# The last graph layer, the expert stage and the closing stage of a graph network written as one program per engine

## The chip, the cores and the metric

The kernel runs on one core of one Trainium2 chip. The metric is device time in microseconds (us). The kernel before took 4182.46 us, the median of 3 runs from 4177.61 to 4183.99.

The core has five instruction streams: TensorE (PE in the profile, with its weight loads as PEld), VectorE (DVE), ScalarE (ACT), GpSimd (POOL) and SyncE (SP). They meet through semaphores only. SP issues nearly all transfers here; POOL issues the indirect ones, whose row addresses come from a table.

## The reference, cut to what matters

The input is 6250 rows of 256 numbers and 200000 edges. The part that the change touches is the end:

```
x = x + gnn(layernorm(x)) + mix(layernorm(x))     # three graph layers; the mix is ready long before
xn = layernorm(x)
logits = xn @ gate_w + gate_b                      # 16 experts
topk_vals, topk_idx = top_k(logits, 2); topk_w = softmax(topk_vals)
h = relu(xn @ w1[e] + b1[e]); expert_out = h @ w2[e] + b2[e]
y = xn + topk_w[0] * expert_out[first] + topk_w[1] * expert_out[second]
out = x + (y - mean(y)) / sqrt(var(y) + 1e-5) * gamma + beta
```

## The kernel before, in words

The 6250 rows are 49 tiles of 128 rows (the last has 106). The program is a row of stages, and each stage is a block with one stream of instructions for each engine. A block ends with a meeting: every engine drains, they wait for each other, POOL clears the semaphores of the stage (`stage_semaphores`, line 99) and they wait once more. Three of these stages matter here.

**The last graph layer** (`gnn_layer`, line 1018, third call). PE multiplies a table of edge counts with the rows; DVE finishes the rows, normalises them and routes each to two experts. POOL sends each row to two places in a table in memory, `slot_rows`, sorted by expert, with indirect transfers (line 1362), 98 of them in the layer. When PE has made its last large product, SP loads the 32 halves of the expert weights (lines 1111 and 1114, 512 KB each), over the buffers that PE has just left. POOL ends with a wait until all its rows have landed; then comes the meeting.

**The expert stage** (`expert_stage`). The sorted rows are up to 113 tiles, each of one expert. SP loads `b1` and `beta`, and then for each tile its rows (`load`, line 1678) and `b2` (line 1683). Before its first row can be loaded, POOL has to fill the rows behind each expert's last one with a harmless row (`fill`, line 1708, 16 indirect transfers, four in flight); `load` waits for a count of the fills that have landed. PE turns the rows, multiplies with `w1`, turns the result, multiplies with `w2` (lines 1751, 1759, 1768, 1778); ACT and DVE take the results out; POOL sends the tile's results to their tokens (`send`, line 1725, 113 indirect transfers), each after the one before it has landed, and adds `beta` to one tile of `h` beside each of the first 49. POOL ends with a wait until all sends have landed; then comes the meeting.

**The closing stage** (`combine_stage`). SP issues six loads of pairs of rows, then the load of `gamma` (line 1907), then one load and one store for each tile. DVE waits for `gamma` before its first instruction. For tile t, ACT scales the second row (line 1938); DVE adds the first, scaled ("sum" below, line 1961), and takes the moments ("stats", line 1967, aggregated by line 1973, with the small constant added by line 1974); POOL raises the variance to the power -1/2 ("power", line 871); DVE makes the shift from mean and that power ("shift", line 1964); ACT normalises (line 1944); DVE multiplies with `gamma` ("scaled", line 1970); POOL adds `h` ("res", line 1930) and SP stores. The order on DVE is written out by hand. In one turn of its loop DVE works at three tiles: sum(t), shift(t-1), stats(t), scaled(t-2), aggregation and constant of t. POOL's turn is power(t), res(t-3).

Of the kernel before, what the change touches and what calls it, by code (L numbers as in the profile page):

```python
# [11 lines left out]
P = 128  # L12
# [1005 lines left out]
def gnn_layer(nc, mem, layer, g, f):  # L1018
# [4 lines left out]
    with ExitStack() as ctx:  # L1023
# [22 lines left out]
        if routed:  # L1046
# [17 lines left out]
            route_turn, tables_ready, tables_ps = sem("route_turn"), sem("tables_ready"), sem("tables_ps")  # L1064
            parts = lambda t, n: t[:].rearrange("p e m -> p (e m)")[:, 0:E * 2 * n].rearrange("p (e m) -> p e m", e=E)

        with nc.Block() as block:
            @block.sync
            def _(sp):
# [37 lines left out]
                if routed:  # L1107

                    sp.wait_ge(batch_done, BATCHES * (CHUNKS + 1))
                    for e in range(E):  # L1110
                        sp.dma_start(mem.w1[:, e, :, :], f["w1"][e].rearrange("(a p) f -> p a f", p=P)).then_inc(mem.weights_in, 16)
                        if e == E - 1:
                            sp.wait_ge(z_ps, 4 * CHUNKS + 1 + CREDIT)
                        sp.dma_start(mem.w2[:, e, :, :], f["w2"][e].rearrange("(a p) f -> p a f", p=P)).then_inc(mem.weights_in, 16)

            @block.tensor
            def _(pe):
# [158 lines left out]
                with pe.register(f"top_{layer}") as top:  # L1276
# [3 lines left out]
                    with pe.Else():  # L1280
                        everything(F32)

            @block.scalar
            def _(act):
# [57 lines left out]
                if routed:  # L1342
                    take_normal(CHUNKS - 1, 3)
                    take_normal(CHUNKS, 0)

            if routed:
                @block.gpsimd
                def _(pool):
# [38 lines left out]
                    for k in range(2):  # L1387
                        pool.wait_ge(sent[k], 16 * 8 * (CHUNKS // 2) + (32 if k == (CHUNKS - 1) % 2 else 0))

            @block.vector  # L1390
            def _(dve):
# [240 lines left out]
                if routed:  # L1632
# [4 lines left out]
                    tile_tables()  # L1637


def expert_stage(nc, mem, f):  # L1640


    with ExitStack() as ctx:
        sb = lambda n, s, d: ctx.enter_context(nc.sbuf_tensor(n, s, d))
        sem = ctx.enter_context(stage_semaphores(nc))
        bank, h = mem.bank, mem.h
        FT = FF // P
        b1_rows, b1T = sb("b1_rows", [E * FT, P], F32), sb("b1T", [P, E * FT], F32)
        xs, xT = sb("slot_x", [P, 4, ROW], F32), sb("slot_xT", [P, D], F32)
        hid, hT = sb("hidden", [P, FF], F32), sb("hidden_T", [P, 2, FT, P], F32)  # L1650
        base, y, to = sb("row_plus_b2", [P, 4, D], F32), sb("slot_y", [P, 4, D], F32), sb("slot_to", [P, 4], I32)
        no_row, beta = sb("no_row", [P, ROW], F32), sb("h_beta", [P, D], F32)
        x_in, base_in, y_out, filled = ([sem(f"{n}{j}") for j in range(4)] for n in ("slot_in", "b2_in", "slot_sent", "rows_filled"))
        flipped, xT_ready, hid_ps, hid_ready, hid_flip_a, hid_flip_b, hT_ready, y_ps, y_ready = (
            sem(n) for n in ("slot_flipped", "slot_xT_ready", "hid_ps", "hid_ready", "hid_flip_a", "hid_flip_b", "hT_ready_e", "y_ps", "y_ready"))
        b1_flipped, b1_ready, hid_last, rows_ready, no_row_set = (sem(n) for n in ("b1_flipped", "b1_ready", "hT_dve", "last_rows_filled", "no_row_set"))
        gates_own, b1_in, beta_in, exp_out, base_ready, base_own, turn = (
            sem(n) for n in ("gates_own", "b1_in", "beta_in", "exp_out", "base_ready", "slot_to_ready", "send_turn"))
        load_v = mem.slot_rows.rearrange("(t p) d -> t p d", p=P)
        PEEL = 8  # L1660

        def run(eng, body):
            four_steps(eng, -2, XT, PEEL, body)

        def expert_of(eng, u):
            return eng.value_load(mem.tile_expert[0:1, bass.ds(u.value(), 1)], min_val=0, max_val=E - 1)

        with nc.Block() as block:
            @block.sync
            def _(sp):  # L1670
                def load(u):

                    rows_of = sp.value_load(mem.tile_need[0:1, bass.ds(u.value(), 1)], min_val=1, max_val=E)
                    at = sp.value_load(mem.tile_row[0:1, bass.ds(u.value(), 1)], min_val=0, max_val=E * REGION // P - 1)
                    after(sp, flipped, u + -3)
                    after(sp, base_ready, u + -3)
                    sp.wait_ge(rows_ready, rows_of)
                    sp.dma_start(xs[:, u.slot(4), :], load_v[at]).then_inc(x_in[u.slot(4)], 16)

                def load_b2(u):  # L1680
                    e = expert_of(sp, u)
                    after(sp, y_ready, u + -3)
                    sp.dma_start(base[:, u.slot(4), :], f["b2"][bass.ds(e, 1), :].rearrange("o d -> (o d)").partition_broadcast(P)).then_inc(base_in[u.slot(4)], 16)

                sp.dma_start(b1_rows[:], f["b1"].rearrange("e (a p) -> (e a) p", p=P)).then_inc(b1_in, 16)
                sp.dma_start(beta[:], f["beta"].partition_broadcast(P)).then_inc(beta_in, 16)
                load(Count(None, 0))
                load_b2(Count(None, 0))
                load(Count(None, 1))

                def step(t):
# [390 lines left out]
```

## Time and profile before

| what | us |
|---|---|
| median of 3 runs | 4182.46 |
| the profiled execution, whole | 4181.54 |
| its span, first to last instruction | 4179.7 |
| PE busy in the span | 3413.7 |
| DVE busy | 2482.8 |
| POOL busy | 485.9 |

The span divides into the sorting and building of the tables (to 1466 us), the three graph layers (to 3550), the expert stage (to 4047) and the closing stage (to the end). Rows of the timeline give the start and the length of an instruction in us, then engine, line, operation, what it writes and reads, and in brackets for how long its engine sat idle before it and what ended that. Where a "q" follows an engine's name, the instruction is one of its sequencer (waits, drains, transfers issued).

### The profile page before, as it was taken

Reading aid. Unit: us, or ns where it says so; the run is one execution under the profiler, and the core shown is the slowest. Engines: PE = TensorE matmul, PEld = TensorE weight load, DVE = VectorE, ACT = ScalarE, POOL = GpSimd, SP = SyncE. Lnnn points to the kernel's source line nnn. Section 1 sums busy time; section 2 is a strip of 40 time slices with the busy share of each in tenths; the row PEclk is TensorE's granted clock in tenths of the full one; section 3 lists DMA queues with packets and bytes.
Section 4 is the critical chain, followed back from the end, with each engine's and each line's share of the span. In section 5 each row is a group of like instructions: output and inputs, shape, how many; then the busy total and the mean of one; then the engine's idle time right before and its main releaser. Section 6 shows DMA issues by size and latency. Waiting matters only on the chain. (4 is left out here: it accounts for less than half of the span.)

```text
span 4179.7 us, 67497 instructions
## 1 busy us (share of the span) xinstructions
PE 3413.7 (82%) x14978; PEld 2530.4 (61%) x14980; DVE 2482.8 (59%) x6458; ACT 1073.2 (26%) x2364; POOL 485.9 (12%) x512
## 2 busy tenths in 40 slices
PE   1878627776666679999989999999999995999950
PEld 0555414444333268888878888878888884666640
DVE  7997779999987687777761111123333333455547
ACT  0431103478999900000000000000000000222223
POOL 1530010000000000000000000000111112442225
PEclk6987559999999889999999999999999997999985
DMA  3000001245555467777767777768777777333334
GB/s 92 1 1 31 32 20 76 108 182 225 238 244 241 191 236 240 241 241 240 246 205 254 245 245 245 245 205 272 265 256 262 258 263 244 108 95 97 96 97 140
DMA packets 225859, 754.75 MB, mean 181 GB/s; under 512 B 27616, under 2 KB 104055, under 8 KB 224207
## 3 DMA queue, kind: packets, MB, share of 16 engines
q1 hardware_dynamic: 177492, 558.61, 41.2%
q10 hardware_dynamic: 36396, 163.77, 9.6%
q0 software_dynamic: 11856, 31.03, 2.0%
q8 instruction: 49, 0.80, 0.1%
q14 instruction: 66, 0.54, 0.0%
HBM read 552.44 MB, written 200.85 MB: 180 GB/s over the span
## 5 line engine op out<-in xcount | busy, mean ns | idle before, releaser
L1134 PE MATMUL psum<-counts_slot,h_hi 128*128 128x512 f32 x3456 | 1113.7, 403 | 33.2 <-DMA counts_slot<-counts 33.2
L1134 PE MATMUL psum<-counts_slot,h_lo 128*128 128x512 f32 x3456 | 1071.6, 391 | 0.0
L943 PE MATMUL psum<-hot_col,hot_lane 128*128 128x512 bf16 x2208 | 585.6, 403 | 249.0 <-DVE hot_col L918 166.7
L1134 PEld LDWEIGHTS psum<-counts_slot,h_lo 128*128 128x128 f32 x3456 | 651.3, 188 | 139.9
L1134 PEld LDWEIGHTS psum<-counts_slot,h_hi 128*128 128x128 f32 x3456 | 638.0, 189 | 156.2 <-issue 35.1
L943 PEld LDWEIGHTS psum<-hot_col,hot_lane 128*128 128x128 bf16 x2208 | 308.2, 145 | 526.7 <-issue 456.1
L918 DVE TENSOR_SCALAR hot_col<-iota_h,step_cols 128x512 bf16<-128x512 f16 x2208 | 606.0, 357 | 0.0
L1455 DVE TENSOR_TENSOR z<-psum,bn_rows 128x256 f32<-128x256 f32 x147 | 62.4, 425 | 820.7 <-PE psum L1163 819.2
L1440 DVE TENSOR_TENSOR bn_rows<-bn_rows,counts_slot 128x512 f32<-128x512 f32 (+1 forms) x612 | 404.1, 660 | 50.6 <-DVE bn_rows L1440 36.4
L968 ACT COPY bucket_tiles<-psum 128x512 f32<-128x512 f32 (+1 forms) x637 | 360.7, 566 | 193.9 <-POOLq L954 173.6
L971 ACT COPY psum<-zeros 128x512 f32<-128x512 f32 x636 | 382.7, 602 | 0.1
L1293 ACT COPY hT<-psum 128x256 f32<-128x256 f32 x147 | 54.8, 373 | 999.0 <-PE psum L1144 999.0
L1371 POOL IOTA score_int<- 128x16 int32 x1 | 0.1, 147 | 2183.1 <-POOLq L100 2183.1
L916 DVE TENSOR_TENSOR hot_lane<-step_lanes,iota_g 128x1024 bf16<-128x1024 f16 x276 | 192.4, 697 | 71.1 <-PE psum L943 70.4
L1759 PE MATMUL psum<-w,slot_xT 128*128 x452 | 214.8, 598 | 1.3 <-issue 0.6
L1778 PE MATMUL psum<-w,hidden_T 128*128 x904 | 213.8, 379 | 0.2 <-issue 0.2
L1836 DVE COPY hidden<-psum 128x512 f32<-128x512 f32 x113 | 78.1, 691 | 183.7 <-PE psum L1768 170.8
L1778 PEld LDWEIGHTS psum<-w,hidden_T 128*128 128x128 f32 x904 | 163.0, 190 | 18.0 <-issue 0.5
L1159 PE MATMUL psum<-wr,hT 128*128 128x256 f32 x588 | 153.8, 384 | 2.0 <-DVE z L1456 2.0
L1163 PE MATMUL psum<-wl,agg 128*128 128x256 f32 x588 | 152.1, 381 | 0.0
L1725 POOL DMA_INDIRECT token_out<-slot_y,slot_to x113 | 109.9, 973 | 313.6 <-DVE slot_y L1851 302.7
L1297 ACT COPY ffn_rows_T<-psum 128x256 f32<-128x256 f32 x49 | 18.3, 374 | 484.2 <-PE psum L1170 484.2
(324 smaller groups left out, 3676.1 us busy)
## 6 DMA issues: line engine op xcount, KB each, us to landing
counts_slot<-counts SPq DMA_DIRECT2D x576, 768.0 KB, 4.1
counts<-bucket_tiles ACTq DMA_DIRECT2D x180, 768.0 KB, 3.3
w<-in_L_ffn_w SPq DMA_DIRECT2D x32, 512.0 KB, 9.7
slot_x<-slot_rows SPq DMA_DIRECT2D x113, 129.0 KB, 2.2
row_plus_b<-in_L_ffn_b SPq DMA_DIRECT2D x113, 128.0 KB, 3.0
counts<-bucket_tiles ACTq DMA_DIRECT2D x12, 1024.0 KB, 3.9
token_rows<-token_out SPq DMA_DIRECT2D x48, 256.0 KB, 2.7
counts_slot_last<-counts SPq DMA_DIRECT2D x36, 256.0 KB, 2.7
```

What stands on the lines that cost most here:

```text
L916: nc.vector.tensor_tensor(hot_lane[:, j], each, iota_g[:], ALU.is_equal)
L918: nc.vector.tensor_scalar(hot_col[:, j, i, :], iota_h[:], mem.cols[:, bass.ds(g * GROUP + i, 1)], None, ALU.is_equal).then_inc(hots, 1)
L943: nc.tensor.matmul(mem.psum[:, bass.ds(bank, CHUNK)], hot_lane[:, j, :, i], hot_col[:, j, i, :], start=False, stop=False, skip_group_check ...
L968: nc.scalar.copy(out, mem.bank[t % BANKS][:, 0:out.shape[-1]]).then_inc(evicted, 1)
L971: nc.scalar.copy(mem.bank[(t - 1) % BANKS], mem.zeros[:]).then_inc(cleared, 1)
L1134: last = nc.tensor.matmul(sums_of[parity(n)][a][:, :], form(rows[:, s, a * P:(a + 1) * P]), form(cells), start=start, stop=stop)
L1159: nc.tensor.matmul(out[:, 0:D], hT[:, i % 2, a, :], wr[:, a, :], start=(a == 0), stop=(a == HALVES - 1))
L1163: last = nc.tensor.matmul(out[:, D:2 * D], agg[:, a, i * P:(i + 1) * P], wl[:, a, :], start=(a == 0), stop=(a == HALVES - 1))
L1440: last = nc.vector.tensor_tensor(to, to, part, ALU.add)
L1725: pool.indirect_dma_start(out=mem.token_out, out_offset=bass.IndirectOffsetOnAxis(ap=to[:, u.slot(4):u.slot(4) + 1], axis=0), in_=y[:, u.s ...
L1759: last = nc.tensor.matmul(bank[1][:, :], xT[:, a * P:(a + 1) * P], w1[:, e, a * FF:(a + 1) * FF], start=(a == 0), stop=(a == HALVES - 1))
L1778: last = nc.tensor.matmul(bank[4 + u.slot(2)][:, 0:D], hT[:, u.slot(2), k, :], w2[:, e, k * D:(k + 1) * D], start=(k == 0), stop=(k == FT ...
```

## The change

Layer, expert stage and closing stage become one block in the last layer. `expert_stage` and `combine_stage` turn into functions that return one program per engine, which the last layer's streams call at their ends. The two meetings between the three go away; what they ordered is now ordered by semaphores:

- SP, behind the weights, waits for the routing tables (`tables_ready`), issues `b1` and `beta`, then waits until the tables are written (`tables_done`) and all of the layer's rows have landed (`sent`), and goes on with the loads.
- POOL waits only for `tables_ready` before it starts the fills; the wait for its own sends is gone.
- In the closing part SP issues `gamma` first, then waits for the experts' last results (`token_rows`), then issues the six loads. POOL counts its additions of `beta` and waits for 49 of them, which are on its own stream.
- The buffers of the expert stage are placed behind the weights, over those of the layer; those of the closing part over the weights; `gamma` has a place of its own, behind the experts' buffers.
- In DVE's loop of the closing part, shift(t-1) stands behind scaled(t-2) and no longer ahead of stats(t).

One meeting is left, at the end of the kernel.

On SP, at the passage from the layer to the experts (`w` are the weights, `b_rows` is `b1`, `TENSOR_LOAD` and the `ISA` row behind it read a table entry into a register), before:

```order
L1114 DMA w<-in_L_ffn_w 128x4x256
L1067 UNCONDITIONAL_BRANCH
L1669 UNCONDITIONAL_BRANCH
L1685 DMA b_rows<-in_L_ffn_b 64x128
L1686 DMA h_beta<-in_L_ffn_beta 128x256
L1673 TENSOR_LOAD const_f
```

and now:

```order
L1119 DMA w<-in_L_ffn_w 128x4x256
L1692 DMA b_rows<-in_L_ffn_b 64x128
L1693 DMA h_beta<-in_L_ffn_beta 128x256
L1679 TENSOR_LOAD const_f
```

The two branches, between which the meeting lies, are gone; the transfers follow each other directly.

On POOL, at the passage from the experts to the closing part (`acc_mv` holds mean and power), before:

```order
L1725 DMA token_out<-slot_y,slot_to 12502x256 x4
L1668 UNCONDITIONAL_BRANCH
L99 ISA
L1919 UNCONDITIONAL_BRANCH
L871 TENSOR_TENSOR acc_mv<-acc_mv,minus_half 128x1 x4
L1930 TENSOR_TENSOR res<-acc_norm,h 128x256
```

and now:

```order
L1735 DMA token_out<-slot_y,slot_to 12502x256 x4
L871 TENSOR_TENSOR acc_mv<-acc_mv,minus_half 128x1 x4
L1933 TENSOR_TENSOR res<-acc_norm,h 128x256
```

The power of the closing part stands right behind the last sends; the clearing of semaphores (`L99`) is now only at the very end.

On DVE, one turn of the closing loop, before:

```order
L1961 SCALAR_TENSOR_TENSOR acc<-token_rows,gates,acc 128x256
L1964 SCALAR_TENSOR_TENSOR acc_shift<-acc_mv 128x1
L1967 BN_STATS acc_stats<-acc 128x6
L1970 TENSOR_TENSOR acc_norm<-acc_norm,ffn_gamma 128x256
L1973 BN_AGGR acc_mv<-acc_stats 128x2
L1974 TENSOR_SCALAR acc_mv<-acc_mv 128x1
```

and now:

```order
L1962 SCALAR_TENSOR_TENSOR acc<-token_rows,gates,acc 128x256
L1965 BN_STATS acc_stats<-acc 128x6
L1968 TENSOR_TENSOR acc_norm<-acc_norm,ffn_gamma 128x256
L1971 SCALAR_TENSOR_TENSOR acc_shift<-acc_mv 128x1
L1974 BN_AGGR acc_mv<-acc_stats 128x2
L1975 TENSOR_SCALAR acc_mv<-acc_mv 128x1
```

The shift has moved two places back, behind stats and scaled; nothing else in the turn differs.

The diff, cut to its core (the bodies of the two stages that only changed their indentation are left out):

```diff
-def gnn_layer(nc, mem, layer, g, f):
+def gnn_layer(nc, mem, layer, g, f, out):
...
+            ready = {"tables_ready": tables_ready, "tables_done": sem("tables_done"),
+                     "sent": [(sent[k], 16 * 8 * (CHUNKS // 2) + (32 if k == (CHUNKS - 1) % 2 else 0)) for k in range(2)]}
+            experts = expert_programs(nc, mem, f, new_sem, ready)
+            combine = combine_programs(nc, mem, f, out, new_sem, ready)
...
                         sp.dma_start(mem.w2[:, e, :, :], f["w2"][e].rearrange("(a p) f -> p a f", p=P)).then_inc(mem.weights_in, 16)
+                    experts["sync"](sp)
+                    combine["sync"](sp)
...
                     send(CHUNKS - 1, 5)
-                    for k in range(2):
-                        pool.wait_ge(sent[k], 16 * 8 * (CHUNKS // 2) + (32 if k == (CHUNKS - 1) % 2 else 0))
+                    experts["gpsimd"](pool)
+                    combine["gpsimd"](pool)
...
                     tile_tables()
-
-
-def expert_stage(nc, mem, f):
+                    dve.sem_inc(ready["tables_done"], 1)
+                    experts["vector"](dve)
+                    combine["vector"](dve)
+
+
+def expert_programs(nc, mem, f, sem, ready):
...
+        sp.wait_ge(ready["tables_ready"], 1)
+        sp.dma_start(b1_rows[:], f["b1"].rearrange("e (a p) -> (e a) p", p=P)).then_inc(b1_in, 16)
+        sp.dma_start(beta[:], f["beta"].partition_broadcast(P)).then_inc(beta_in, 16)
+        sp.wait_ge(ready["tables_done"], 1)
+        for k, n in ready["sent"]:
+            sp.wait_ge(k, n)
+        load(Count(None, 0))
+        load_b2(Count(None, 0))
+        load(Count(None, 1))
...
+    def gpsimd(pool):
+        pool.wait_ge(ready["tables_ready"], 1)
+        nc.gpsimd.memset(no_row[:], 0.0).then_inc(no_row_set, 1)
...
+    ready["token_rows"] = [(y_out[k], 16 * len(range(k, XT, 4))) for k in range(4)]
...
+def combine_programs(nc, mem, f, out, sem, ready):
...
+        sp.dma_start(gamma[:], f["gamma"].partition_broadcast(P)).then_inc(in_b, 16)
+        for k, n in ready["token_rows"]:
+            sp.wait_ge(k, n)
+        for t in range(DEEP):
+            load(t)
...
+    def gpsimd(pool):
+        pool.wait_ge(ready["beta_added"], TILES)
...
-                    if 0 <= u < TILES:
-                        dve.wait_ge(rstd_ready, u + 1)
-                        nc.vector.scalar_tensor_tensor(out=shift[:, u % 4:u % 4 + 1], in0=old[:, 0:1], scalar=-1.0, in1=old[:, 1:2], op0=ALU.mult, op1=ALU.mult).then_inc(moments, 1)
                     if t < TILES:
                         dve.wait_ge(summed, t + 1)
                         stats = chain.issue(nc.vector.bn_stats(st[:, t % 2, :], a))
                     if v >= 0:
                         dve.wait_ge(normed, v + 1)
                         nc.vector.tensor_tensor(b, b, gamma[:], ALU.mult).then_inc(scaled, 1)
+            if 0 <= u < TILES:
+                dve.wait_ge(rstd_ready, u + 1)
+                nc.vector.scalar_tensor_tensor(out=shift[:, u % 4:u % 4 + 1], in0=old[:, 0:1], scalar=-1.0, in1=old[:, 1:2], op0=ALU.mult, op1=ALU.mult).then_inc(moments, 1)
...
-        with ExitStack() as held:
-            held.enter_context(nc.sbuf_tensor("weights_held", [P, E * (HALVES * FF + FF // P * D)], F32))
-            expert_stage(nc, mem, f)
-        combine_stage(nc, mem, f, out)
```

## Rows read from the trace of the kernel before

**Rows 1.** Busy time by stretch: start:end, length, engines (instructions), PE clock, DMA share, GB/s

```profile
3536.00:3542.00 6.00, 0.00 (x0) 0.00 (x0) 0.00 (x0) 0.00 (x0) 0.00 (x0) 0.50 1.04 364
3570.00:4027.00 457.00, 456.23 (x2001) 315.84 (x2000) 243.76 (x670) 111.19 (x335) 144.97 (x161) 1.00 0.33 95
4062.00:4168.00 106.00, 0.00 (x0) 0.00 (x0) 85.56 (x261) 43.18 (x87) 61.14 (x87) 0.50 0.50 150
```

**Rows 2.** Timeline from the layer's last send to the experts' first product

```profile
3532.05 1.57 POOL L1362 DMA_INDIRECT slot_rows<-ffn_rows,ffn_where  x1 [0.30 <-issue]
...
3549.84 0.32 POOL L1701 MEMSET no_row<- 128x258 f32 x1 [16.22 <-POOLq L100]
...
3550.60 0.99 POOL L1708 DMA_INDIRECT slot_rows<-no_row,rows_beyond  x1 [0.28 <-POOL no_row L1703]
...
3554.72 0.36 SPq L1678 DMA_DIRECT2D slot_x<-slot_rows  x1
...
3562.24 3.78 PE L1759 MATMUL psum<-w,slot_xT 128*128 x4
```

**Rows 3.** Line 1067, end of the layer's block: min/median/max ns, first and last start

```profile
L1067 POOLq DRAIN  x3: 34/34/8073, 1467.0 to 3540.8; - x3
```

**Rows 4.** Transfers issued from 3500 to 3575 us: median us to landing

```profile
slot_rows<-no_row,rows_beyond POOLq DMA_INDIRECT x16, 3.8
slot_rows<-ffn_rows,ffn_where POOLq DMA_INDIRECT x10, 6.7
```

**Rows 5.** Line 1668, end of the expert block

```profile
L1668 POOLq DRAIN  x1: 9298/9298/9298, 4037.1 to 4037.1; - x1
```

**Rows 6.** Timeline from the experts' last send to the first sum

```profile
4034.53 0.96 POOL L1725 DMA_INDIRECT token_out<-slot_y,slot_to  x1 [2.32 <-DMA token_out<-slot_y,slot_to]
4047.31 2.71 SPq L1899 DMA_DIRECT2D token_rows<-token_out  x6
4049.94 0.51 ACT L1938 ACTIVATE acc<-token_rows,gates 128x256 f32<-128x256 f32 x1 [22.25 <-DMA token_rows<-token_out]
...
4054.05 0.48 DVE L1961 SCALAR_TENSOR_TENSOR acc<-token_rows,gates,acc 128x256 f32<-128x256 f32 x1 [22.48 <-DMA ffn_gamma<-in_L_ffn_gamma]
```

**Rows 7.** Timeline of one turn of the closing loop, DVE and POOL

```profile
4100.06 0.47 DVE L1961 SCALAR_TENSOR_TENSOR acc<-token_rows,gates,acc 128x256 f32<-128x256 f32 x1
4100.22 0.72 POOL L871 TENSOR_TENSOR acc_mv<-acc_mv,minus_half 128x1 f32<-128x1 f32 x1 [1.03 <-DVE acc_mv L1974]
4100.92 0.72 POOL L1930 TENSOR_TENSOR res<-acc_norm,h 128x256 f32<-128x256 f32 x1
4100.98 0.67 DVE L1964 SCALAR_TENSOR_TENSOR acc_shift<-acc_mv 128x1 f32<-128x1 f32 x1 [0.44 <-POOL acc_mv L871]
4101.58 0.41 DVE L1967 BATCH_NORM_STATS2 acc_stats<-acc 128x6 f32<-128x256 f32 x1
...
4101.91 0.40 DVE L1970 TENSOR_TENSOR acc_norm<-acc_norm,ffn_gamma 128x256 f32<-128x256 f32 x1
...
4102.24 0.17 DVE L1973 BATCH_NORM_AGGREGATE acc_mv<-acc_stats 128x2 f32<-128x6 f32 x1
...
4102.51 0.48 DVE L1961 SCALAR_TENSOR_TENSOR acc<-token_rows,gates,acc 128x256 f32<-128x256 f32 x1
```

**Rows 8.** The tiles acc_shift and acc_norm: ns min/median/max over the stage

```profile
L1964 DVE SCALAR_TENSOR_TENSOR acc_shift<-acc_mv x49: 159/671/676, 4056.3 to 4171.8; 128x1 f32<-128x1 f32 x49
...
L1970 DVE TENSOR_TENSOR acc_norm<-acc_norm,ffn_gamma x49: 401/402/534, 4058.4 to 4173.1; 128x256 f32<-128x256 f32 x49
L1930 POOL TENSOR_TENSOR res<-acc_norm,h x49: 713/718/978, 4061.8 to 4174.2; 128x256 f32<-128x256 f32 x49
```

**Rows 9.** Line 1895, end of the kernel

```profile
L1895 POOLq DRAIN  x1: 1286/1286/1286, 4173.7 to 4173.7; - x1
L1895 SPq COMPARE_BRANCH  x1: 38/38/38, 4178.8 to 4178.8; - x1
```

**Rows 10.** Page, costliest groups, a copy on DVE: busy us, mean ns, idle before

```profile
L1836 DVE COPY hidden<-psum 128x512 f32<-128x512 f32 x113 | 78.1, 691 | 183.7 <-PE psum L1768 170.8
```

More of the change, by code:

```diff
@@ L1281, in _ @@
                         everything(F32)
+                if routed:
+                    experts["tensor"](pe)
             @block.scalar
@@ L1344, in _ @@
                     take_normal(CHUNKS, 0)
+                    experts["scalar"](act)
+                    combine["scalar"](act)
             if routed:
@@ L2029, in program @@
         with ExitStack() as place:
-            mem.w1 = place.enter_context(nc.sbuf_tensor("w1", [P, E, HALVES, FF], F32))[:]
-            mem.w2 = place.enter_context(nc.sbuf_tensor("w2", [P, E, FF // P, D], F32))[:]
+            sbp = lambda n, s, d: place.enter_context(nc.sbuf_tensor(n, s, d))
+            mem.w1, mem.w2 = sbp("w1", [P, E, HALVES, FF], F32)[:], sbp("w2", [P, E, FF // P, D], F32)[:]
+            tiles_of = FF // P
+            mem.expert_buffers = [sbp("b1_rows", [E * tiles_of, P], F32), sbp("b1T", [P, E * tiles_of], F32), sbp("slot_x", [P, 4, ROW], F32), sbp("no_row", [P, ROW], F32),
+                                  sbp("h_beta", [P, D], F32), sbp("row_plus_b2", [P, 4, D], F32), sbp("slot_xT", [P, D], F32), sbp("hidden", [P, FF], F32),
+                                  sbp("hidden_T", [P, 2, tiles_of, P], F32), sbp("slot_y", [P, 4, D], F32), sbp("slot_to", [P, 4], I32)]
+            gamma = sbp("ffn_gamma", [P, D], F32)
+        with ExitStack() as place:
+            sbp = lambda n, s, d: place.enter_context(nc.sbuf_tensor(n, s, d))
+            mem.deep = 6
+            mem.combine_buffers = [gamma, sbp("token_rows", [P, mem.deep, 2, D], F32)] + [sbp(n, [P, 4, D], F32) for n in ("acc", "acc_norm", "res")] \
+                + [sbp("acc_stats", [P, 2, 6], F32), sbp("acc_mv", [P, 4, 2], F32), sbp("acc_shift", [P, 4], F32)]
         with ExitStack() as mid:
@@ L2037, in program @@
             for layer in range(LAYERS):
-                gnn_layer(nc, mem, layer, {k: a["L0_gnn_" + k] for k in ("Wl", "Wr", "gamma", "b", "rmean", "beta")}, f)
-        with ExitStack() as held:
-            held.enter_context(nc.sbuf_tensor("weights_held", [P, E * (HALVES * FF + FF // P * D)], F32))
-            expert_stage(nc, mem, f)
-        combine_stage(nc, mem, f, out)
+                gnn_layer(nc, mem, layer, {k: a["L0_gnn_" + k] for k in ("Wl", "Wr", "gamma", "b", "rmean", "beta")}, f, out)
 INPUTS = ["x", "src", "dst"] + ["L0_gnn_" + k for k in ("mask_embed", "Wl", "Wr", "b", "gamma", "beta", "rmean", "rvar")] \
```

518 lines of the change are left out of this document (242 added, 276 removed).

## The prediction

> **What bounds the kernel now.** I read the busy time by stretch first, to see which stretches have an engine at its limit and which have none [rows 1]. In the expert stage PE is busy 456.23 of 457 us at a granted clock of 1.00, that is 2.4 GHz: nothing that the change does off PE can shorten that. In the last 106 us of the closing stage no engine is full (DVE 85.56, POOL 61.14) and the DMA share is a half: there a chain through several engines sets the time. The timeline around the two passages comes next, then the sequencers' drains at the blocks' ends, since a passage in which nobody is busy has to be explained by waits.
>
> First passage: POOL issues its last row transfer at 3532.05, done at 3533.62; the first tile is loaded at 3554.72 and the first expert product starts at 3562.24 [rows 2]. POOL's drain starts at 3540.8, when its rows have landed (its wait stands ahead of the drain), and lasts 8.07 us [rows 3]. Second passage: the last send starts at 4034.53, the first load of the closing stage at 4047.31, the first sum at 4054.05, which waits for `gamma` although ACT could have handed it its operand at 4049.94 + 0.51 = 4050.45 [rows 6]. POOL's drain takes 4037.1 to 4046.4, 9.30 us [rows 5]. So the meetings are nearly all POOL's drain after indirect transfers; the same line's other drains, in blocks without such transfers, take 34 ns [rows 3].
>
> Closing loop: a turn takes 4102.51 - 4100.06 = 2.45 us [rows 7]; check: 261 DVE instructions at six to a turn are 43.5 turns in 106 us, 2.44 each [rows 1]. The turn's chain is constant, power, shift, stats, scaled, aggregation, constant. The shift is one element per lane, 0.16 us at its shortest, but 0.67 as a rule [rows 8]: it starts 0.06 after res and ends when res ends [rows 7]. DVE's shift is held off while POOL's res reads.
>
> **The change, part by part.** All terms are made against the profiled execution: 4181.54 us, of which 4179.7 is the span; it lies 0.9 below the median of 4182.46.
>
> *First meeting gone.* POOL goes on to the fills at 3533.62. Memset to first fill was 3550.60 - 3549.84 = 0.76, so the first fill starts at 3534.4. It meets the last weights: from 3536 to 3542 the engines of DMA move 364 GB/s at a share of 1.04 [rows 1]. The row transfers issued in that crowd landed after 6.7 us, the fills after 3.8 [rows 4]; I take 6.7, the row of the same moment, and the fill lands at 3541.1. By 3.8 it would be 3538.2, and then SP's own wait for the rows, over by 3540.8, would be last. Behind either, SP still reads two table entries: with about 1.0 us for these the first load goes at 3541.9 instead of 3554.72. That is 12.8 us; I enter **12.5**, with 9 (a fill that lands 3 us later still, since four fills now take turns with weights) and 14 (nothing beside the rows' landing) as ends. The rest follows the first load as before: PE's start needs `b1`, which now queues behind the weights and lands with them at 3542 to 3543.5, and the weights themselves; both are there before the first product, at 3562.24 - 12.5 = 3549.7. The fills themselves, 16 of about 1.3 us, begin 16 us earlier and are not late for any later tile. If this cover went (weights after 3549.7), each us would cost one.
>
> The row says that transfers of POOL's queue land 2.9 us later in the weights' crowd [rows 4]. The Trainium skill, "DMA: Bandwidth & Descriptors", section "Queues, rings and completion order", says that each DMA engine goes round robin between the queues it has work for, a packet at a time. By that rule an earlier fill is paid for with a slower landing, against the change, and the term is the 12.8 of the crowded row; without it, it is 12.9, bounded by the rows' landing. So the rule costs little here.
>
> *Second meeting gone, `gamma` first.* SP's wait is over when the last results land, 4037.0, ahead of POOL's old drain at 4037.1; the first load moves from 4047.31 to about 4037.05, 10.3 us. `gamma` has landed long before, so the first sum follows ACT: 4050.45 + 0.05 instead of 4054.05, 3.55 us. Together **13.9**, ends 12.5 and 14.5. Behind it the sums need loads 1 to 5, which land about a us apart; ACT's operands are then ahead of DVE.
>
> *The drain that is left.* POOL's two long drains, 8.07 us behind 98 indirect transfers and 9.30 behind 16 + 113 = 129, are off the path, but the kernel's last drain now stands behind all 227. Before, it ended at 4173.7 + 1.29 = 4175.0, while SP's wait for the last stores lasted until 4178.8 [rows 9]: 3.8 us are hidden. The line through the two points is 4.2 + 0.040 us per transfer: 13.2 us for 227, of which 9.4 would show. If the price is capped at what was seen, 9.3, then 5.5 show. If 100 us of other work clears it, nothing shows. No row has a drain long after its transfers. I enter **7 lost**, ends 0 and 9.4.
>
> *The shift made later.* New turn, counted from the start of a sum, by the old starts [rows 7]: sum to 0.47; stats at 0.51 (it waits for the sum); scaled 0.33 behind it, at 0.84; power 0.16 to 0.86, as before; res at 0.86. Scaled and shift now stand where power is done anyway, so DVE no longer waits for it (0.44 us in each turn before). But scaled and res start within 0.02 of each other, and both the stretched scaled (534 against 402 ns) and the stretched res (978 against 718) show that these two hold each other off as well, by whoever is first [rows 8]. Of scaled's 0.40 some 0.28 are its 256 elements (512 take 0.69 in the copy of [rows 10]) and 0.12 its start; I take the same start for res. If scaled is first, it ends at 1.24, res then reads for 0.72 - 0.12 = 0.60, to 1.84, and holds the shift until about 1.86; an instruction starts 0.08 before the end of the one ahead (stats and scaled, 0.33 apart at a length of 0.41), so aggregation starts at 1.78, and the next sum 0.27 later (4102.51 - 4102.24): a turn of 2.06, by rounding. If res is first, it runs to 1.58, scaled needs another 0.28, the shift follows unhindered to 1.94, and the turn is 2.13. I take 2.09. 44 turns with a res beside them save 44 x (2.45 - 2.09) = 15.8; the first four turns and the last, without a res in the way, about 1.2. **17**. Ends: a turn that stays at 2.45 (0 saved) and one with no holding-off, 0.84 + 0.33 + 0.08 + 0.27 = 1.52 (41 saved). ACT is no limit: its two instructions are 43.18 us in 43.5 turns, 1.0 each [rows 1], and the normalised tile is needed a turn later than the shift. Loads and stores, 384 KB a turn, need 188 GB/s at 2.09, half of the 364 seen.
>
> The rows show who holds whom [rows 7, 8]. The Trainium skill, "SBUF — State Buffer", section "Who interferes with whom", says that a DVE instruction with two SBUF inputs and a GpSimd one that reads SBUF exclude each other, whichever started first having the ports for its whole length. Sum, scaled and shift have two; stats has one. By this rule the turn cannot reach 1.52 and ends at 2.06 or 2.13; without it it would be 1.52.
>
> Extra signals on POOL's 49 additions and the new SP waits cost nothing: POOL idles between sends (2.32 us ahead of the last, [rows 6]).
>
> Sum: 12.5 + 13.9 + 17 - 7 = 36.4. 4181.5 - 36.4 = 4145.1, plus 0.9 for the median: **4146**.
>
> **The rivals.**
> - *The last drain is short*, because the work between has cleared it. For: the drain's price may be for unfinished bookkeeping only; against: at 3540.8 all had landed, and it still took 8.07 [rows 3]. Gain 43.4: 4139.
> - *The shift gives nothing*: held off by res wherever it stands, and scaled too, so that a turn stays between 2.3 and 2.45. For: the starts lie 0.02 apart; against: POOL's own 0.72 + 0.72 leave a us of each turn free. Gain 36.4 less 10 to 17: 4156 to 4163, say 4160.
> - *No holding-off at all*, turn 1.52: another 24 saved, 4122. Against: the 671 ns of the shift.
> - *Slower than before*: the chain of sends in the expert stage becomes its bound. Each send waits for the landing of the one before: 2.32 + 0.96 = 3.3 us [rows 6] against 4.1 us per tile on PE (457 us for 2001 products at 18 to a tile, 111 tiles). If landings became slower, it decides from 4.1 on, and at 4.1 + 36.4/113 = 4.4 us the whole gain is eaten; at 4.6 the time is about 4205. For: 0.8 us of slack is not much; against: no transfer is added beside the experts, the fills end earlier.
>
> **How the numbers follow.** Likeliest case 0.52 (its own range 4137 to 4154, from the ends of the two passages and the drain); short drain 0.23; shift gives little 0.14; no holding-off 0.05; slower 0.03; the change not doing what it says (a wait that puts the passages back, 4165 to 4182) 0.03. The range for 8 in 10 is 4131 to 4159: it takes in the short drain and most of the third case. A measurement of this kernel can tell 0.2%, 8.4 us, from no change. Faster than that are all cases but the last two and a sliver of the third: 0.94; within 0.2%: 0.03; slower: 0.03.
>
> **What would show it.** In the profile of the changed kernel: the first load of a tile near 3542, the first product near 3550; the first load of the closing part within 0.2 us of the last send's landing, the first sum 3.2 us later, waiting for ACT and not for `gamma`; turns of 2.06 or 2.13 us, shift or scaled stretched beside res, none waiting for power; POOL's last drain of 9 to 13 us ending behind the stores. Wrong would be the prediction if fills land after 3545, if a turn is over 2.3, or if the drain is short or very much longer than 13.

## The result and the profile after

The changed kernel took 4141.26 us, the median of 4 runs from 4139.44 to 4150.87; the kernel before, on the same chip, took 4183.09. The ratio is 0.9904, with a 95% interval of 0.9891 to 0.9917: 40 us or 1% gained, where 36.4 were forecast. The profiled execution took 4142.3 us with a span of 4139.5.

**First passage.** The timeline of the changed kernel, which answers to [rows 2] (start, length, engine, line, operation, tiles; in brackets the idle time and what ended it):

```profile
3531.48 1.57 POOL L1373 DMA_INDIRECT slot_rows<-ffn_rows,ffn_where  x1 [0.30 <-issue]
...
3533.81 0.99 POOL L1718 DMA_INDIRECT slot_rows<-no_row,rows_beyond  x1 [0.28 <-POOL no_row L1713]
...
3541.79 0.36 SPq L1684 DMA_DIRECT2D slot_x<-slot_rows  x1
...
3545.99 0.36 PE L1748 MATMUL psum<-const_f,b_rows 64*128 64x64 f32 x1 [21.85 <-DMA b_rows<-in_L_ffn_b]
...
3549.55 2.07 PE L1766 MATMUL psum<-w,slot_xT 128*128 x2 [0.38 <-issue]
```

POOL goes from its last row straight to the fills. From the start of the last send to the first load it is 10.31 us, against 22.67 before, so 12.36 saved; the layer itself was 0.57 us earlier in this execution. `b1` is turned at 3545.99, ahead of the first product, but 2.5 us later than the forecast had it. The first product comes 12.69 earlier than before.

**Second passage**, answering to [rows 6]:

```profile
4017.86 0.42 DVE L1857 TENSOR_TENSOR slot_y<-psum,row_plus_b 128x256 f32<-128x256 f32 x1 [1.30 <-PE psum L1785]
...
4021.24 0.96 POOL L1735 DMA_INDIRECT token_out<-slot_y,slot_to  x1 [2.35 <-DMA token_out<-slot_y,slot_to]
4023.67 6.57 SPq L1900 DMA_DIRECT2D token_rows<-token_out  x9
4026.24 1.15 ACT L1940 ACTIVATE acc<-token_rows,gates 128x256 f32<-128x256 f32 x2 [11.86 <-DMA token_rows<-token_out]
4026.85 0.48 DVE L1962 SCALAR_TENSOR_TENSOR acc<-token_rows,gates,acc 128x256 f32<-128x256 f32 x1 [8.56 <-ACT acc L1940]
```

From the last send to the first sum it is 5.61 us instead of 19.52, so 13.91 saved, and the sum waits for ACT and no longer for `gamma`.

**One turn of the closing loop**, answering to [rows 7], DVE first and then POOL:

```profile
4075.60 0.48 DVE L1962 SCALAR_TENSOR_TENSOR acc<-token_rows,gates,acc 128x256 f32<-128x256 f32 x1
4076.11 0.43 DVE L1965 BATCH_NORM_STATS2 acc_stats<-acc 128x6 f32<-128x256 f32 x1
4076.46 0.41 DVE L1968 TENSOR_TENSOR acc_norm<-acc_norm,ffn_gamma 128x256 f32<-128x256 f32 x1
4076.78 0.68 DVE L1971 SCALAR_TENSOR_TENSOR acc_shift<-acc_mv 128x1 f32<-128x1 f32 x1
4077.39 0.17 DVE L1974 BATCH_NORM_AGGREGATE acc_mv<-acc_stats 128x2 f32<-128x6 f32 x1
4077.59 0.15 DVE L1975 TENSOR_SCALAR acc_mv<-acc_mv 128x1 f32<-128x1 f32 x1
4077.66 0.48 DVE L1962 SCALAR_TENSOR_TENSOR acc<-token_rows,gates,acc 128x256 f32<-128x256 f32 x1
```

```profile
4075.77 0.72 POOL L871 TENSOR_TENSOR acc_mv<-acc_mv,minus_half 128x1 f32<-128x1 f32 x1 [0.38 <-DVE acc_mv L1975]
4076.46 0.99 POOL L1933 TENSOR_TENSOR res<-acc_norm,h 128x256 f32<-128x256 f32 x1
4077.82 0.72 POOL L871 TENSOR_TENSOR acc_mv<-acc_mv,minus_half 128x1 f32<-128x1 f32 x1 [0.37 <-DVE acc_mv L1975]
```

A turn is 2.06 us instead of 2.45. The operation "scaled" comes through in its 0.41; res, started beside it, is stretched to 0.99; the shift starts at 4076.78 and ends with res, 4077.46 against 4077.45. Over the whole stage (ns min/median/max, first and last start), answering to [rows 8]:

```profile
L1971 DVE SCALAR_TENSOR_TENSOR acc_shift<-acc_mv x49: 154/679/682, 4029.1 to 4125.7; 128x1 f32<-128x1 f32 x49
...
L1968 DVE TENSOR_TENSOR acc_norm<-acc_norm,ffn_gamma x49: 405/408/958, 4030.3 to 4127.1; 128x256 f32<-128x256 f32 x49
L1933 POOL TENSOR_TENSOR res<-acc_norm,h x49: 721/988/990, 4033.3 to 4128.1; 128x256 f32<-128x256 f32 x49
```

The median of res went from 718 to 988 ns, and the stage from the first sum to the end of the last res from 120.84 to 101.96 us: 18.9 saved.

**The last drain**, line 1072, answering to [rows 9]:

```profile
L1072 POOLq DRAIN  x3: 34/34/10087, 1466.0 to 4128.1; - x3
...
L1072 SPq COMPARE_BRANCH  x1: 38/38/38, 4132.7 to 4132.7; - x1
```

POOL's drain is issued beside its last res, at 4128.1, and ends at 4138.2, 9.4 us after that res (4128.81). SP's wait for the stores is over at 4132.7. So 5.5 us of the drain show.

In spans, by the time from the last res to the end (4.8 before, 10.7 now) 5.9 are lost, and the sum closes: 0.6 + 12.4 + 0.3 (experts) + 13.9 + 18.9 - 5.9 = 40.2 = 4179.7 - 4139.5.

### The profile page after: what moved, and what is told of

The parts are those of the page before. It is cut to its first block and busy times, and to the rows that moved or that the text cites. A ratio compares the mean times of both kernels' runs of the same rounds, so it can differ in the third digit from the quotient of the medians.

```text
span 4139.5 us, 67448 instructions
## 1 busy us (share of the span) xinstructions
PE 3407.9 (82%) x14978; PEld 2529.2 (61%) x14980; DVE 2484.3 (60%) x6458; ACT 1073.3 (26%) x2364; POOL 497.3 (12%) x512
```

## The experiments

Theory: the two passages, the turn and the drain are separate terms; the passages were POOL's drains, and the turn is what res and DVE's two-input operations leave of it. The main rivals: the terms overlap, or the turn is set by something else. Kernels one to four ran on one chip (before: 4182.28), the next four on another (4181.69), the last three on a third (4183.36). Ratios are to the kernel before on the same chip, with their 95% intervals.

**1. The shift alone.** The kernel before, with only its shift moved behind scaled:

```
-            if 0 <= u < TILES: ... shift ...          # ahead of stats
             if v >= 0: ... scaled ...
+            if 0 <= u < TILES: ... shift ...          # behind scaled
```

> The kernel before with one change: on DVE the shift of the closing loop stands behind scaled; both meetings stay. Theory (the loop gains by itself, because scaled, res and shift then take turns instead of shift waiting for power and then for res): the turn falls from 2.45 to 2.06 us, 18.9 us less in all, about 4164 us; POOL's drains stay at 8.1, 9.3 and 1.3 us. Rival (the loop is shorter in the changed kernel because its program or its loads start differently there): the turn stays at 2.45, about 4183.

Measured: 4163.16 (5 runs, 4160.58 to 4167.58), ratio 0.9952, 0.9939 to 0.9966: 19 us less. Its res:

```profile
L1930 POOL TENSOR_TENSOR res<-acc_norm,h x49: 717/988/989, 4065.1 to 4159.9; 128x256 f32<-128x256 f32 x49
```

Res and the shift (0.68, as a rule, after 0.67 before) have the durations of the changed kernel, and the turn is 2.06. The term is the shift's place and needs nothing of the merging.

**2. The merging alone.** The changed kernel with the shift put back ahead of stats (the same lines the other way round).

> The changed kernel with the shift put back ahead of stats; no meetings. Theory: the passages keep their 12.4 + 13.9 us and the last drain its 5.5 us shown, so the time is the changed kernel's plus 18.9: about 4160 us, turn 2.45. Rival (the last drain is long only because the shorter loop leaves it less time): then the longer loop hides it, the last drain falls under 6 us, and the time is about 4155.

Measured: 4166.86 (6 runs, 4162.42 to 4173.26), ratio 0.9965, 0.9953 to 0.9977: 15 us less, 7 fewer than expected. Its profiled execution (4163.99) has the old turn of 2.45 us, and the end of the changed kernel:

```profile
L1072 POOLq DRAIN  x3: 34/34/10545, 1467.7 to 4150.2; - x3
...
L1072 SPq COMPARE_BRANCH  x1: 38/38/38, 4155.3 to 4155.3; - x1
```

The drain is over at 4160.7, 5.4 us after SP's wait. So the terms at the end are as they were; what differs lies at the start of the experts. First product at 3551.1 instead of 3549.55, and TensorE's clock up later (stretch, length, busy us of PE, PEld, DVE, ACT, POOL, granted clock, DMA share, GB/s), first the changed kernel, then this one:

```profile
3554.00:3558.00 4.00, 2.88 (x11) 1.45 (x11) 0.80 (x3) 1.00 (x3) 2.96 (x4) 1.00 0.40 86
```

```profile
3554.00:3558.00 4.00, 3.17 (x6) 1.13 (x5) 1.16 (x3) 0.37 (x1) 2.59 (x3) 0.50 0.53 176
```

In the same stretch, some 4 us after the first product, the engine still runs at 0.50 (1.2 GHz) here and at 1.00 (2.4 GHz) in the changed kernel; from the first product to the last send it is 473.9 us instead of 471.7. The other kernels below, which begin the experts with the same instructions, show that this place wanders (run 5). That accounts for the 3.7 us by which this profiled execution exceeds the sum; the median lies another 2.9 above it, for which there is no trace. The two halves, 19.1 and 15.4, make 34.5 of the 38 to 42 measured for the whole, within the widths of the intervals: nothing here speaks against the terms simply adding.

**3. The drain put back into the first passage.** The changed kernel, with POOL's old wait and a drain ahead of the fills:

```
     def gpsimd(pool):
+        for k, n in ready["sent"]:
+            pool.wait_ge(k, n)
+        pool.drain()
```

> The changed kernel with POOL waiting for the landing of the layer's rows and one drain ahead of the fills, and no meeting. Theory (the meeting cost its time by POOL's drain): a drain of about 8.1 us behind 98 transfers, the first load of a tile about 11.5 us later than in the changed kernel, near 3553, the last drain behind 129 transfers 9.0 to 9.5 us; the time about 4152. Rival (the meeting costs by its rounds of waiting and the start of a new block): the drain is short without a meeting, the first load at most 3 us later, the time at most 4145.

Measured: 4155.27, one run. The drain and the load behind it:

```profile
L1713 POOLq DRAIN  x1: 8071/8071/8071, 3543.7 to 3543.7; - x1
```

```profile
3555.76 0.36 SPq L1684 DMA_DIRECT2D slot_x<-slot_rows  x1
```

Without any meeting the first load is at 3555.76, a us later than the kernel before had it [rows 2]; behind the start of the last send (3534.96) it is 20.8 us, of the 22.67 then. So most of the first meeting's price was its drain of 8.07 us with the wait for the rows ahead of it; some 1.9 us are left for the rest of the meeting. The kernel's last drain, now behind 129 transfers instead of 227, takes 10.08 us as before: so the count alone doesn't set it.

**4. Two early drains.** The changed kernel, with POOL drained twice among the experts' sends, so that the last drain finds little:

```
         four_steps(pool, 0, TILES - 1, 4, send_and_add)
-        four_steps(pool, TILES, XT - 1, 4, send)
+        pool.drain()
+        four_steps(pool, TILES, XT - 17, 4, send)
+        pool.drain()
+        four_steps(pool, XT - 16, XT - 1, 4, send)
```

> The changed kernel with two drains more on POOL, in the expert stage behind the sends of tiles 48 and 96. Theory (a drain is paid for the indirect transfers since the drain before): the first takes 9 to 11 us behind 163 transfers, the second about 6 behind 48, both covered by the four result buffers, since POOL needs 3.3 us per tile and PE gives it 4.1; the last, behind 16, is under 5 us and hidden beside the stores: 5.5 us less than the changed kernel, about 4136 us. Rival A (a drain behind indirect transfers has one price, whatever their number): the last stays at 9 to 10 and the time at 4141. Rival B (the drains stop PE): 5 to 15 us more, 4146 to 4156.

Measured: 4141.72 (4 runs, 4137.98 to 4145.35), ratio 0.9902, 0.9887 to 0.9917: no gain on the changed kernel's 0.9904. Its three drains (the first two with a send in them, the last with the last res) and SP's wait:

```profile
L1744 POOLq DRAIN  x1: 7414/7414/7414, 3763.5 to 3763.5; - x1
```

```profile
L1746 POOLq DRAIN  x1: 5341/5341/5341, 3964.1 to 3964.1; - x1
```

```profile
L1072 POOLq DRAIN  x3: 34/34/2142, 1466.4 to 4133.2; - x3
...
L1072 SPq COMPARE_BRANCH  x1: 38/38/38, 4137.8 to 4137.8; - x1
```

The last drain ends at 4135.3, ahead of SP's wait: from the last res to the end of the span it is 5.5 us instead of 10.7, so the theory holds at the end. It fails in the size of the first drain: 7.4 us behind 163 transfers, where 9 to 11 were expected and the kernel before shows 8.07 behind 98 [rows 3]; the number of transfers since the last drain does not set the price by itself. The 5.2 us gained at the end are lost before. TensorE is hardly held up (0.6 us from the first product to the last result); the sends are:

```profile
4026.45 0.96 POOL L1735 DMA_INDIRECT token_out<-slot_y,slot_to  x1 [2.23 <-issue]
```

```profile
4021.24 0.42 DVE L1860 TENSOR_TENSOR slot_y<-psum,row_plus_b 128x256 f32<-128x256 f32 x1 [1.30 <-PE psum L1788]
```

The last result is taken out at 4021.24 and sent 5.2 us later; in the changed kernel it is 3.4 (4017.86 to 4021.24, above). From tile to tile the distance was mostly 1.2 to 1.4 us up to the first early drain, and 4.6 or more behind it, up to the last four sends: POOL stays one tile behind, though a send can take as little as 3.2 us and a tile takes 4.1. One sign: each of the 48 sends between the two early drains starts just when the next tile's result is out, or up to 0.6 us behind that, though it has to wait only for its own. Why, the runs don't tell. That is 1.8 of the 5.2; 2.8 more are the later first product, 3552.4. The early drains can't be its cause, since the first stands at 3763.5; run 5 looks at it.

**5. The changed kernel again**, unaltered.

> The changed kernel once more, unaltered, to see how far its time wanders and where. Theory: the early drains did what they were to do at the end, and the changed kernel with them lost the same 5 us again only because its profiled execution began the experts later (first product 3552.4 instead of 3549.6 us, TensorE's clock up at about 3555 instead of 3552 us), which executions do by themselves. Then the changed kernel's own median here lies a few us above the 4141.3 of its first comparison, 4142 to 4146 us, and its profiled execution may show the later start without any early drain. Rival: 4141 again, with the first product at 3549.6 us, and the early drains cost what they save.

Measured: 4143.34 (5 runs, 4139.08 to 4150.7), ratio 0.9911, 0.9896 to 0.9926. First product at 3551.1, last send at 4023.2 without any early drain. In this kernel and the others here that leave the start of the experts as it is, profiled executions had the first product between 3546.4 (run 9) and 3554.0 (run 11), and the layer's last send between 3529.9 and 3533.8. So a few us between two kernels' profiles at this place say nothing, and the theory stands: the early drains lose about 2 us by the late sends, not 5. The traces also show what the start follows. SP issues the load of `beta` behind the weights and `b1`; in run 9, the earliest, and in run 11, the latest:

```profile
3536.01 0.59 SPq L1693 DMA_DIRECT2D h_beta<-in_L_ffn_beta  x1
```

```profile
3543.10 0.58 SPq L1693 DMA_DIRECT2D h_beta<-in_L_ffn_beta  x1
```

From the end of this row to the first product it is 9.8 and 10.3 us; in all ten profiles without the first meeting or a drain in its place it lies between 9.6 and 10.3, while the row itself wanders by 7. So it is SP's way through the weights that moves the start, and no later instruction. Whether they pay is asked twice more, in runs 7 and 10.

**6. No shift at all.** DVE takes off the mean and multiplies by `gamma` in one operation, ACT scales behind it, POOL adds `h`:

```
-  act:  norm = acc * rstd + shift       dve: norm *= gamma;  shift = -mean * rstd
+  dve:  norm = (acc - mean) * gamma     act: norm *= rstd
```

> The changed kernel with the shift taken out of the closing loop: VectorE takes the mean off and multiplies by gamma in one scalar_tensor_tensor (128x256), ScalarE multiplies by the reciprocal deviation behind it, GpSimd adds h last. Theory (GpSimd's addition and VectorE's operations with two tensor inputs in SBUF exclude each other, and that sets the turn): sum 0.48, centre 0.48 and addition 0.72 us exclude each other, 1.68, with the seams 1.75 to 1.85 us a turn instead of 2.055, 47 turns, 10 to 14 us less: 4127 to 4132 us if the changed kernel has 4141. Rival (the turn is set by GpSimd's and ScalarE's chain, or ScalarE becomes the bound): 2.0 us a turn or more, 4139 us or later.

Measured: 4144.8 (5 runs, 4142.67 to 4149.4), ratio 0.9914, 0.99 to 0.9927: nothing gained. The theory, that the sum of the operations that exclude each other sets the turn, falls. The new operation is stretched and the turn stays at 2.05 us; the chain of waits (start, length, what) shows a circle that I hadn't seen:

```profile
L1966 DVE SCALAR_TENSOR_TENSOR acc_norm<-acc,acc_mv,ffn_gamma x49: 468/1001/1003, 4030.5 to 4126.5; 128x256 f32<-128x256 f32 x49
```

```profile
4073.29 0.72 POOL acc_mv L871
4074.01 0.69 POOL res L1933
4074.70 0.61 issue
...
4075.34 0.72 POOL acc_mv L871
```

Power, then res; DVE's operation, started beside res, ends only behind it; aggregation and constant, which stand behind that on DVE, are the 0.61 in which POOL waits for its next power. The changed kernel has the same circle: its rows above have power 0.72, res to 4077.45, the shift to 4077.46, aggregation, constant, and POOL idle for 0.37 before the next power.

**7. The same with the two early drains** of run 4.

> The kernel without the shift (v1_centre) and GpSimd's two early drains among the experts' sends (as in e3_early_drains). Theory: the last drain goes under the last stores, 5.5 us less than v1_centre, and TensorE does not notice the early drains, about 4122 to 4126 us. Rival: the early drains hold up the experts by as much as they save, so within 2 us of v1_centre.

Measured: 4139.02 (4 runs, 4136.74 to 4141.26), ratio 0.9894, 0.9879 to 0.9909: 5.8 us less than run 6.

**8. A res that only writes.** The changed kernel, with a write of zeros in place of the addition, which leaves `h` out:

```
-                nc.gpsimd.tensor_tensor(res[...], norm[...], h[...], ALU.add)
+                nc.gpsimd.memset(res[...], 0.0)
```

> The changed kernel with GpSimd's last addition (res = normalised + h) replaced by a memset of res, so h is not added: GpSimd then writes as many elements but reads none. Theory (what holds the shift is that GpSimd reads two tensors while VectorE's operation wants two): the shift takes 0.15 us in every turn, the turn falls to about VectorE's own 1.5 to 1.6 us, and the kernel to 4117 to 4122 us. Rival (any GpSimd operation on tiles beside it holds VectorE): the shift still ends only with the memset, 0.4 us or longer, and the turn stays at 1.75 us or more.

Measured: 4118.4, one run. Shift and turn:

```profile
L1971 DVE SCALAR_TENSOR_TENSOR acc_shift<-acc_mv x49: 151/153/160, 4030.8 to 4104.3; 128x1 f32<-128x1 f32 x49
```

```profile
4075.56 0.47 DVE L1962 SCALAR_TENSOR_TENSOR acc<-token_rows,gates,acc 128x256 f32<-128x256 f32 x1
...
4076.39 0.30 POOL L1933 MEMSET res<- 128x256 f32 x1
4076.41 0.41 DVE L1968 TENSOR_TENSOR acc_norm<-acc_norm,ffn_gamma 128x256 f32<-128x256 f32 x1
...
4077.09 0.48 DVE L1962 SCALAR_TENSOR_TENSOR acc<-token_rows,gates,acc 128x256 f32<-128x256 f32 x1
```

A turn is 1.53 us and the shift is never held. The memset is over before the shift begins, so the shift alone would not tell a writing res from a short one; but scaled lies beside the memset for 0.28 us and takes its 0.41, and the memset takes 0.30, against 0.31 in the last one, which has no operation of DVE beside it. So neither holds the other. The Trainium skill, "SBUF — State Buffer", section "Who interferes with whom", says that an operation of DVE with two inputs in SBUF contends with one of GpSimd that reads SBUF, and not with one that only writes it; these rows agree.

**9. The circle cut by the order.** The changed kernel with the same instructions in another order: on DVE sum(t), scaled(t-3), stats, aggregation, constant of t, shift(t-1); on POOL res ahead of power:

```
             if v >= 0:                       # now v = t - 3
                 ... scaled ...
+            if t < TILES: ... bn_stats, bn_aggr, + EPS ...
+            if 0 <= u < TILES: ... shift ...
 def gpsimd(pool):
     for t in range(TILES + 3):
+        if u >= 0: ... res ...
         if t < TILES: ... power ...
-        if u >= 0: ... res ...
```

> The changed kernel with the closing loop's order changed and nothing else: VectorE takes sum, scaled (of three turns back), moments, variance plus epsilon, and the shift last; GpSimd adds h ahead of its power, so that the addition begins when scaled ends. Theory (the turn is a circle: variance, GpSimd's power 0.72 us, its addition 0.99 us, the shift held until then, the next variance; the exclusion matters because the addition meets operations with two inputs): in this order the addition lies beside the moments, which ran unstretched beside GpSimd, and the circle is cut: sum 0.51, scaled 0.35, addition 0.72 and seams, 1.70 to 1.85 us a turn instead of 2.055, addition back at 0.72 us; 10 to 16 us less, 4126 to 4133 us where the changed kernel has 4142. Rival (it is the total of operations that exclude each other or some other wait, as the kernel without the shift kept 2.055): 2.0 us or more, 4139 us or later.

Measured: 4122.37 (4 runs, 4116.34 to 4128.94), ratio 0.9858, 0.9843 to 0.9873: about 20 us less than the changed kernel, more than expected. The turn:

```profile
4065.37 0.47 DVE L1962 SCALAR_TENSOR_TENSOR acc<-token_rows,gates,acc 128x256 f32<-128x256 f32 x1
4065.45 0.80 POOL L871 TENSOR_TENSOR acc_mv<-acc_mv,minus_half 128x1 f32<-128x1 f32 x1
...
4065.77 0.41 DVE L1965 TENSOR_TENSOR acc_norm<-acc_norm,ffn_gamma 128x256 f32<-128x256 f32 x1
...
4066.10 0.41 DVE L1968 BATCH_NORM_STATS2 acc_stats<-acc 128x6 f32<-128x256 f32 x1
4066.26 0.72 POOL L1930 TENSOR_TENSOR res<-acc_norm,h 128x256 f32<-128x256 f32 x1
...
4066.84 0.16 DVE L1973 SCALAR_TENSOR_TENSOR acc_shift<-acc_mv 128x1 f32<-128x1 f32 x1
4066.92 0.47 DVE L1962 SCALAR_TENSOR_TENSOR acc<-token_rows,gates,acc 128x256 f32<-128x256 f32 x1
```

Res falls on stats and aggregation and takes 0.72 again, the shift 0.16; POOL goes from power to res to power without a gap, 1.55 us a turn. The estimate of 1.70 to 1.85 had res begin with the end of scaled; it begins with the end of power. POOL is now the bound of the loop. From the first sum to the end of the last res it is 79.5 us instead of 101.96: 22.5 us less, so the gain lies in the loop and not in the start of the experts. Both engines' orders were changed together; what each gives alone was not run.

**10. The same with the two early drains.**

> v3_order and the two early drains among the experts' sends. Theory: the last drain goes under the last stores; 3 to 6 us less than v3_order, 4122 to 4129 us. Rival: the early drains cost the experts what they save, within 2 us of v3_order.

Measured: 4120.32 (5 runs, 4114.36 to 4120.72), ratio 0.9843, 0.9829 to 0.9856: the best of all, and faster than both kernels (0.9904 and 0.9911 for the changed one). Against run 9 it is 2.1 less, with intervals that overlap. The three pairs with and without early drains (0.5 more, 5.8 less, 2.1 less; the first across two chips) lie about the 3 that the traces give (5.2 at the end less 2 at the sends); the medians alone don't settle a gain.

**11. `gamma` behind the six loads.** In the changed kernel:

```
-        sp.dma_start(gamma[:], ...)          # ahead of the wait for the experts' results
 ...
         for t in range(DEEP):
             load(t)
+        sp.dma_start(gamma[:], ...)
```

> The changed kernel with gamma's load issued behind the six loads of the closing loop, as the kernel before had it, so that its part of the second passage shows apart. Theory: gamma then lands last, the first sum waits for it, some 3.5 us later behind the first closing load than the 3.2 us of the changed kernel; 3 to 4 us more in all, about 4145 us. Rival: the loads land together and the first sum moves by under 1 us.

Measured: 4150.07, one run. Its passage:

```profile
4028.42 2.71 SPq L1900 DMA_DIRECT2D token_rows<-token_out  x6
...
4035.44 0.48 DVE L1962 SCALAR_TENSOR_TENSOR acc<-token_rows,gates,acc 128x256 f32<-128x256 f32 x1 [12.36 <-DMA ffn_gamma<-in_L_ffn_gamma]
```

From the first load to the first sum it is 7.0 us instead of 3.2: 3.8 of the passage are `gamma`'s place. The whole is 6.7 above run 5; 2.8 of this was there by the last send (4026.0 instead of 4023.2), at the place that wanders.

## Why the prediction was right

- *First meeting, 12.5:* 12.4 in the profile. Fill and load came where forecast (3534.4 and 3541.9; 3533.81 and 3541.79). The first fill landed after 7.0 us, near the 6.7 of the crowded row that was entered. Run 3 shows that the drain was most of the price; over the repeated profiles of this passage (9.9 to 11.4 us from send to load) the term lies between 11.3 and 12.8. One step was right only in its sum: "the rest follows the first load as before". `b1` was turned between 3543.6 and 3551.0, not at 3542 to 3543.5; the first tile's rows were turned 4.6 to 6.6 us behind their load instead of 3.3, and then the first product followed after 2.1 to 2.3 us instead of 4.25. In the first profile this makes 7.8 instead of 7.5, over the ten 6.7 to 8.9. So the cover was thinner than forecast, and that the two differences nearly cancel is luck. Counted to the first product instead of the first load, the term lies between 10.0 and 13.7.
- *Second meeting, 13.9:* 13.9; the part of `gamma`, 3.55, was 3.8 in run 11.
- *Last drain, 7 lost:* 5.5 to 5.9. The line of 0.040 us per transfer was wrong, the end with a price capped at what was seen was right: 8.07 us behind 98 transfers, 9.30 behind 129, 9.4 behind 227, and 10.08 with a res in it whether 129 or 227 lie behind. That a cap is the rule is not shown: behind 163 it was 7.4 (run 4). The rival of a short drain fell: 100 us of other work did not clear it. A drain in between does (run 4), but then holds up the sends.
- *Shift, 17:* 18.9, alone 19 (run 1). The case "scaled first" came, with its 2.06 us; I had entered a middle of it and of "res first". That (1.9) and the drain (1.1) are most of the 3.8 us by which the sum was short; the rest is the layer and the experts, which wander. The forecast's turn without holding-off, 1.52, has its match in run 8: 1.53.
- *The slower rival*, the chain of sends as the bound: it didn't come with the change, but run 4 shows that the slack of the sends is not free, since POOL falls behind by 3.4 us at the first early drain and stays there.
- What the forecast got right by too short an argument: it put the turn together from one sum to the next along DVE's order and said that with the exclusion a turn could not reach 1.52. With this order it can't; run 9 comes to 1.55. The turn is a circle over both engines, constant, power, res, shift, aggregation, constant; run 6 removed the shift and kept the circle, run 9 kept every instruction and cut it, and the turn fell to 1.55.

Still open: what sets the price of POOL's drain between 1.4 and 9.4 us, why the sends don't recover, and why SP gets through its weights several us earlier or later from one execution to the next.

## What to carry to other kernels

Where a stage ends with POOL behind indirect transfers, look for POOL's drain before blaming the meeting; take the meeting away, and count what the last drain will then show. In a loop over several engines write the waits down as a circle, including the operations that merely exclude each other, and then try the order of the same instructions before removing any: here the order was worth 20 us and a removed operation nothing.

## What was not expected of the hardware

- POOL's drain behind indirect transfers is long even when all have landed, and their number alone doesn't set it: 1.4 us behind 16 (2.14 with the last res in it), 8.07 behind 98, 9.30 behind 129, 9.4 behind 227; with the last send still in it, 5.3 behind 48 and 7.4 behind 163. Behind the 227 the last send lay 100 us back.
- Power is also a two-input operation of POOL on tiles in SBUF, of one element per lane. Its usual 0.72 us are not its own length: the last one of the changed kernel, with no sum beside it, takes 0.55.

```profile
4125.05 0.55 POOL L871 TENSOR_TENSOR acc_mv<-acc_mv,minus_half 128x1 f32<-128x1 f32 x1 [0.37 <-DVE acc_mv L1975]
```

  Beside a sum it ends 0.4 us after the sum's end, whether it starts 0.16 after the sum (0.72, changed kernel) or 0.08 (0.80, run 9). So the sum holds it off to its own end, and of POOL's 1.55 us a turn in run 9 some 0.25 are this holding-off, which neither forecast nor run 9's estimate had. Power itself doesn't hold DVE for its length: scaled, beside it in run 9, keeps its 0.41.
